# Graph layer on Trainium2: a regular group's node window goes from 128 to 64 nodes, and two of B's three bf16 parts share one matmul

### What does this kernel compute?

```python
h = jax.nn.relu(_ln(x @ W1 + b1, g1, bt1))
row, col = (edge_index[0], edge_index[1])          # src, dst
h_src = h[row]
ef = jnp.concatenate([h_src, h[col]], axis=1)
edge_weights = jax.nn.sigmoid(jax.nn.relu(ef @ We1 + be1) @ We2 + be2)[:, 0]
aggr = jax.ops.segment_sum(edge_weights[:, None] * h_src, col, num_segments=n)
gate = jax.nn.sigmoid(jnp.concatenate([h, aggr], axis=-1) @ Wg + bg)
h_new = gate * aggr + (1.0 - gate) * h
x_out = _layernorm(x + _ln(h_new, g2, bt2))
```

### Which lines change?

The window of a regular group is 64 nodes wide (NEAR). The load of B brings 64 rows: parts hi and lo side by side on partitions 0 to 63, part mid on partitions 64 to 127, in two transfers instead of one. The lane that the node numbers are compared with counts 0 to 63 twice, so each one-hot column has a one in both halves, and one 128-row matmul adds hi and mid, a second one adds lo (its other 64 rows are zero). ScalarE weighs 64 columns, TensorE's sums have 64 columns, VectorE adds 64. The parts lie in the table in the order hi, lo, mid. The fallback counts in windows of 64; some semaphores are renamed or merged.

```diff
+    NEAR = P // 2
+    NEARS = BLOCKS * P // NEAR
-        b_window = sb("b_window", [P, WINDOWS, 3, D], bf16)
+        b_window = sb("b_window", [P, WINDOWS, 2, D], bf16)
-        weighted = sb("weighted", [P, 2, TILES, P])
+        weighted = sb("weighted", [P, 2, TILES, NEAR])
-        ps_sum = psum[:, 4 * BANK:4 * BANK + P]
+        ps_sum = psum[:, 4 * BANK:4 * BANK + NEAR]
         def nodes_onehotT(eng, i, window):
-            return eng.tensor_scalar(onehotT[:, i, :, :].rearrange("p t n -> p (t n)"), node_bc[:, window, :], lane0[:, 0:1], None, ALU.is_equal)
+            return eng.tensor_scalar(onehotT[:, i, :, :].rearrange("p t n -> p (t n)"), node_bc[:, window, :], lane_near[:, 0:1], None, ALU.is_equal)
...
             for t in range(TILES):
-                for k in range(3):
-                    last = eng.matmul(ps_z[i][:, t, :], onehotT[:, i, t, :], b_window[:, window, k, :], start=(k == 0), stop=(k == 2))
+                eng.matmul(ps_z[i][:, t, :], onehotT[:, i, t, :], b_window[:, window, 0, :], start=True, stop=False)
+                last = eng.matmul(ps_z[i][:, t, :], onehotT[:, i, t, :], b_window[:, window, 1, :], start=False, stop=True)
...
-                last = eng.activation(weighted[:, i, t, :], of[:, t, :], ACT.Copy, scale=weight[:, i, t:t + 1])
+                last = eng.activation(weighted[:, i, t, :], of[:, t, 0:NEAR], ACT.Copy, scale=weight[:, i, t:t + 1])
...
-            return eng.tensor_tensor(aggrT[:, ds(first, P)], aggrT[:, ds(first, P)], ps_sum, ALU.add)
+            return eng.tensor_tensor(aggrT[:, ds(first, NEAR)], aggrT[:, ds(first, NEAR)], ps_sum, ALU.add)
...
+            def near_b(first, window, loaded):
+                of_near = b_table[ds(first, NEAR), :].rearrange("p (k f) -> p k f", k=3)
+                sp.dma_start(b_window[0:NEAR, window, :, :], of_near[:, 0:2, :]).then_inc(loaded, 16)
+                sp.dma_start(b_window[NEAR:P, window, 0, :], of_near[:, 2, :]).then_inc(loaded, 16)
...
-                sp.dma_start(b_window[:, window, :, :], b_table[ds(first, P), :].rearrange("p (k f) -> p k f", k=3)).then_inc(b_loaded[window], 16)
+                near_b(first, window, b_loaded[window])
                 sp.dma_start(node_bc[:, window, :], node_flat[0:1, ds(group * GE, GE)].to_broadcast([P, GE])).then_inc(b_loaded[window], 16)
...
             pool.memset(weighted[:, :, :, :], 0.0)
+            pool.memset(b_window[:, :, :, :], 0.0)
...
+            dve.tensor_scalar(lane_near[:, :], lane0[:, :], NEAR - 0.5, -float(NEAR), ALU.is_gt, ALU.mult).then_inc(chunk_cols_set, 1)
+            dve.wait_ge(chunk_cols_set, 2)
+            dve.tensor_tensor(lane_near[:, :], lane_near[:, :], lane0[:, :], ALU.add)
```

More of the change, by code:

```diff
@@ L242, in gnn_layer @@
         lane0 = sb("lane0", [P, 1])
+        lane_near = sb("lane_near", [P, 1])
         hi_sum = sb("hi_sum", [P, 2, BLOCKS], bf16)
@@ L262, in gnn_layer @@
         unit_weight = sb("unit_weight", [P, 2, 2])
-        shifts = sb("shifts", [P, BLOCKS + 1])
+        shifts = sb("shifts", [P, NEARS + 2])
         eps = sb("eps", [P, 1])
@@ L366, in gnn_layer @@
         slots_free = sem("slots_free")
-        pool_turn = sem("pool_turn")
         local_rows_stored = sem("local_rows_stored")
@@ L423, in gnn_layer @@
         pair_stored = sem("pair_stored")
-        norm_turn = sem("norm_turn")
+        turn_begun = sem("turn_begun")
         gate_psum = sem("gate_psum")
@@ L489, in windows_of @@
         def windows_of(r):
-            return [(r * 2 + j + 1) * 32 for j in range(2)]
+            return [(r * 2 + j + 1) * 48 for j in range(2)]
         def windows_at(eng, r, base):
-            return [eng.snap(r * 64 + (base * 2 + j + 1) * 32, min_val=32, max_val=64 * EDGE_ROUNDS) for j in range(2)]
+            return [eng.snap(r * 96 + (base * 2 + j + 1) * 48, min_val=48, max_val=96 * EDGE_ROUNDS) for j in range(2)]
         def absolute(g):
@@ L520, in spread_onehot @@
         def spread_onehot(eng, g_local, out_onehot):
-            return eng.tensor_tensor(out_onehot, iota.unsqueeze(1).to_broadcast([P, TILES, P]),
-                                     g_local.unsqueeze(2).to_broadcast([P, TILES, P]), ALU.is_equal)
+            for half in range(2):
+                last = eng.tensor_tensor(out_onehot[:, :, half * NEAR:(half + 1) * NEAR], iota[:, 0:NEAR].unsqueeze(1).to_broadcast([P, TILES, NEAR]),
+                                         g_local.unsqueeze(2).to_broadcast([P, TILES, NEAR]), ALU.is_equal)
+            return last
         def nodes_onehotT(eng, i, window):
-            return eng.tensor_scalar(onehotT[:, i, :, :].rearrange("p t n -> p (t n)"), node_bc[:, window, :], lane0[:, 0:1], None, ALU.is_equal)
+            return eng.tensor_scalar(onehotT[:, i, :, :].rearrange("p t n -> p (t n)"), node_bc[:, window, :], lane_near[:, 0:1], None, ALU.is_equal)
         def transpose_onehotT(eng, i):
@@ L718, in _ @@
             sp.dma_start(table[BLOCKS * P:(UNITS + 1) * P, :].rearrange("(b p) f -> p b f", p=P),
-                         weighted[:, 0, :, :].rearrange("p (b t) n -> p b (t n)", b=2)).then_inc(b_padded, 16)
+                         weighted[:, :, :, :].rearrange("p b t n -> p b (t n)")).then_inc(b_padded, 16)
             b_tab = b_table[0:BLOCKS * P, :].rearrange("(b p) (k f) -> p b k f", p=P, k=3)
@@ L820, in _ @@
             for j in range(WINDOWS):
-                sp.wait_ge(b_loaded[j], 32 * len(range(j, EDGE_GROUPS + B_AHEAD, WINDOWS)))
+                sp.wait_ge(b_loaded[j], 48 * len(range(j, EDGE_GROUPS + B_AHEAD, WINDOWS)))
             sp.wait_ge(more_set, 1)
-            any_more = sp.value_load(most_more[0:1, 0:1], min_val=0, max_val=BLOCKS)
+            any_more = sp.value_load(most_more[0:1, 0:1], min_val=0, max_val=NEARS)
             with sp.If(any_more > 0):
@@ L831, in _ @@
                 with sp.Fori(0, GROUPS) as g:
-                    n = sp.snap(done, min_val=1, max_val=GROUPS * BLOCKS)
+                    n = sp.snap(done, min_val=1, max_val=GROUPS * NEARS)
                     sp.wait_ge(more["aggr"], n)
@@ L835, in _ @@
                     first = sp.value_load(first_row[0:1, ds(g + LAG, 1)], min_val=0, max_val=BIG)
-                    last = sp.value_load(last_window[0:1, ds(g, 1)], min_val=2, max_val=BLOCKS)
+                    last = sp.value_load(last_window[0:1, ds(g, 1)], min_val=2, max_val=NEARS)
                     start = sp.value_load(from_row[0:1, ds(g, 1)], min_val=0, max_val=1)
                     with sp.Fori(start, last) as w:
-                        n = sp.snap(done, min_val=1, max_val=GROUPS * BLOCKS)
+                        n = sp.snap(done, min_val=1, max_val=GROUPS * NEARS)
                         sp.wait_ge(more["aggr"], n)
-                        at_node = sp.snap((first + w * P).with_bounds(min_val=0, max_val=BIG + P))
-                        sp.dma_start(b_window[:, 0, :, :], b_table[ds(at_node, P), :].rearrange("p (k f) -> p k f", k=3)).then_inc(more["b_loaded"], 16)
+                        at_node = sp.snap((first + w * NEAR).with_bounds(min_val=0, max_val=BIG + P))
+                        near_b(at_node, 0, more["b_loaded"])
                         sp.reg_add(done, done, 1)
@@ L867, in _ @@
                       allow_small_or_imprecise_dtypes=True).then_inc(consts_set, 1)
-            pool.iota(shifts[:, :], pattern=[[P, BLOCKS + 1]], base=0, channel_multiplier=0,
+            pool.iota(shifts[:, :], pattern=[[NEAR, NEARS + 2]], base=0, channel_multiplier=0,
                       allow_small_or_imprecise_dtypes=True).then_inc(consts_set, 1)
@@ L905, in gather_group @@
                 pool.wait_ge(slots_free, r * SLOTS + (k + 1))
-                pool.sem_inc(pool_turn, 1)
+                pool.sem_inc(turn_begun, 1)
                 for t in range(TILES):
@@ L920, in _ @@
             pool.wait_ge(more_set, 1)
-            any_more = pool.value_load(most_more[0:1, 0:1], min_val=0, max_val=BLOCKS)
+            any_more = pool.value_load(most_more[0:1, 0:1], min_val=0, max_val=NEARS)
             with pool.If(any_more > 0):
@@ L989, in middle @@
                 act.wait_ge(rest1_set, i + 1)
-                act.activation(b_parts[:, i % B_STEPS, :, 1, :], grid(b_f[:, i % 2, :]), ACT.Copy).then_inc(mid_set, 1)
+                act.activation(b_parts[:, i % B_STEPS, :, 2, :], grid(b_f[:, i % 2, :]), ACT.Copy).then_inc(mid_set, 1)
             for i in range(STEPS):
@@ L1120, in _ @@
             act.wait_ge(more_set, 1)
-            any_more = act.value_load(most_more[0:1, 0:1], min_val=0, max_val=BLOCKS)
+            any_more = act.value_load(most_more[0:1, 0:1], min_val=0, max_val=NEARS)
             with act.If(any_more > 0):
@@ L1125, in _ @@
                 with act.Fori(0, GROUPS) as g:
-                    last = act.value_load(last_window[0:1, ds(g, 1)], min_val=2, max_val=BLOCKS)
+                    last = act.value_load(last_window[0:1, ds(g, 1)], min_val=2, max_val=NEARS)
```

(35 more changed lines are left out.)

### What did one profiled run look like?

How to read it: one execution, slowest core, us unless ns; L and a number is a source line. 1 busy time by engine, 2 the same in 40 slices (tenths; PEclk the granted TensorE clock), 3 DMA queues, 4 the chain that set the end, 5 groups by cost and what they waited for, 6 DMA issues and landing times.

```text
span 1671.2 us, 45769 instructions
## 1 busy us (share of the span) xinstructions
PE 1266.1 (76%) x12304; PEld 1095.7 (66%) x12305; DVE 1296.6 (78%) x6314; ACT 791.3 (47%) x2648; POOL 1201.6 (72%) x1260
## 2 busy tenths in 40 slices
PE   7747888766777666665789788788888788788884
PEld 6635555544455555555688787787778787787783
DVE  7889998888888887876567777687777677777776
ACT  5633233322223232223466666566666556566663
POOL 4277777777777777777777777777777777777770
PEclk9979889899888888887899999999999989899996
DMA  7675555555555555555666666676666666667662
GB/s 187 205 209 154 153 153 156 152 149 149 151 150 151 151 150 151 151 150 152 186 206 202 184 196 197 182 205 191 186 204 190 201 183 196 194 187 204 184 201 51
DMA packets 218610, 290.63 MB, mean 174 GB/s; under 512 B 45658, under 2 KB 165806, under 8 KB 218258
## 3 DMA queue, kind: packets, MB, share of 16 engines
q0 software_dynamic: 59328, 162.08, 34.2%
q1 hardware_dynamic: 158132, 126.30, 26.8%
q10 hardware_dynamic: 992, 0.33, 0.1%
HBM read 272.29 MB, written 15.64 MB: 172 GB/s over the span
## 4 chain that ended last, share of the span: by engine, by line
POOL 46%; issue 20%; DVE 11%; DMA 10%; PE 8%; SPq 1%; ACT 1%; DVEq 1%; POOLq 1%; ACTq 0%
POOL region L908 46%; DMA parts<-slot_rows 5%; DMA region<-node_table,idx_stage 3%; PE psum L568 3%; PE psum L543 2%; DMA idx_stage<-src_idx 1%; DVE relu_dot L553 1%; DVE psum L548 1%; DVE onehotT L527 1%; DVE parts L585 1%; PE psum L598 0%; SPq L731 0%; DVEq L1587 0%; DVE parts L584 0%; PE psum L630 0%
## 5 line engine op out<-in xcount | busy, mean ns | idle before, releaser
L908 POOL DMA_INDIRECT region<-node_table,idx_stage x1236 | 1182.2, 956 | 408.9 <-issue 401.2
L568 PE MATMUL psum<-weighted,region 128*128 128x128 f32 x2488 | 387.7, 305 | 0.6 <-DVE aggrT L572 0.6
L543 PE MATMUL psum<-b_window,onehotT 128*128 128x128 bf16 x3708 | 288.6, 234 | 114.7 <-DVE onehotT L527 114.3
L558 ACT ACTIVATE weight<-score,be_bc 128x4 f32<-128x4 f32 x310 | 92.0, 297 | 579.7 <-DVE relu_dot L553 578.9
L562 ACT ACTIVATE weighted<-psum,weight 128x128 f32<-128x128 bf16 x1240 | 353.5, 368 | 16.2 <-PE psum L531 3.6
L568 PEld LDWEIGHTS psum<-weighted,region 128*128 128x128 f32 x2488 | 343.1, 214 | 0.7 <-ACT weighted L562 0.7
L543 PEld LDWEIGHTS psum<-b_window,onehotT 128*128 128x128 bf16 x3708 | 243.1, 105 | 131.6 <-issue 107.8
L553 DVE SCALAR_TENSOR_TENSOR relu_dot<-psum,we_bc 128x128 bf16<-128x128 f32 x1240 | 286.4, 287 | 12.4 <-DVE psum L548 1.3
L548 DVE TENSOR_TENSOR psum<-psum,region 128x512 f32<-128x512 f32 x310 | 213.6, 689 | 73.4 <-SPq L756 73.0
L590 PE MATMUL psum<-parts 128*128 128x500 bf16 (+2 forms) x340 | 111.3, 388 | 122.7 <-DVE parts L585 112.2
L598 PE MATMUL psum<-parts 128*128 128x256 bf16 x1176 | 199.7, 280 | 1.9 <-ACT weighted L562 1.8
(11 more groups left out here) (193 smaller groups left out, 1637.9 us busy)
## 6 DMA issues: line engine op xcount, KB each, us to landing
node_bc<-node_rows SPq DMA_DIRECT2D x312, 128.0 KB
b_window<-b_table SPq DMA_DIRECT2D x312, 96.0 KB
parts<-slot_rows SPq DMA_DIRECT2D x50, 512.0 KB
region<-node_table,idx_stage POOLq DMA_INDIRECT x1236
parts<-node_table SPq DMA_DIRECT2D x50, 128.0 KB
b_table<-parts SPq DMA_DIRECT2D x7, 672.0 KB, 5.8
node_table<-h_all SPq DMA_DIRECT2D x7, 448.0 KB, 3.2
node_table<-aggrT SPq DMA_DIRECT2D x7, 448.0 KB, 3.8
```

The lines of the kernel that those rows point to most:

```text
L543: last = eng.matmul(ps_z[i][:, t, :], onehotT[:, i, t, :], b_window[:, window, k, :], start=(k == 0), stop=(k == 2))
L568: last = eng.matmul(ps_sum, ring[:, slot * TILES + t, D:2 * D], weighted[:, i, t, :], start=(t == 0), stop=(t == TILES - 1))
L908: pool.indirect_dma_start(out=ring[:, k * TILES + t, :], out_offset=None, in_=table[:, :], in_offset=bass.IndirectOffsetOnAxis(ap=idx_stag ...
```

### What were the times without the change?

| | |
|---|---|
| time, median of 3 (lowest to highest) | 1675.4 us (1673.53 to 1678.15) |
| profiled execution: its time, its span | 1673.16 us, 1671.2 us |
| busy: PE, PEld, DVE, ACT, POOL | 76%, 66%, 78%, 47%, 72% |
| chain that ended last | POOL 46%, issue 20%, DVE 11%, DMA 10%, PE 8% |
| mean granted clock of TensorE | 0.90 of full speed |

### What happened to the run time?

Change in run time: +1.9%.

| | before | after |
|---|---|---|
| time, median of 4 (lowest to highest) | 1675.25 us (1673.53 to 1678.15) | 1708.41 us (1699.62 to 1715.13) |
| ratio to before, 95% interval | | 1.0193 (1.0144 to 1.0242) |
| profiled execution: time, span | 1673.16, 1671.2 us | 1708.91, 1707.1 us |
| mean granted clock of TensorE | 0.90 | 0.81 |

The change made the kernel 1.9% slower.

What follows compares the result with a forecast made beforehand. GpSimd's gathers were taken to bound the kernel, so work removed elsewhere gains nothing there; only 2 us behind the last gather goes: 1675.4 - 2 = 1673.4 us, range 1666 to 1678 with 8 chances in 10.

Steps and rivals of the forecast that it cites:

- SyncE gets one more transfer to issue per group, some 0.35 us of 5.05, which it can bear: SyncE's issuing in the regular groups: one added transfer takes some 0.35 us of each 5.05 us group, without slowing the kernel.
- GpSimd sets the pace: In the 309 regular groups, GpSimd's 1236 gathers set the pace: 1.26 us per gather, 5.05 us per group.
- the other engines cost GpSimd at most some 15 us: Between first and last gather: back-to-back gathers fill 1545 of 1560 us, leaving some 15 us at most to other engines.
- Removed work that isn't on the path becomes idle time: On TensorE: removing about 90 us of B matmuls and perhaps half the sums' 388 us only makes it idle.
- Perhaps half of the sums' 388 us: TensorE's sums in the regular groups: the change takes away perhaps half of their 388 us.
- The gain of 2 us behind the last gather: In the 37 us after the last gather: shorter sums, weighing and B matmuls together save 2 us.
- 1.3 of those 2 us: In the chain after the last gather: two sums of 1.81 and 0.96 us lose about 1.3 us.
- The rival named as strongest: GpSimd's 1236 instructions get 0.03 us longer each through disturbance, adding 37 us: 1712 us; slower by over 0.3% given 0.10.

### Why was the prediction wrong?

Forecast were 1673.4 us (1666 to 1678), no measurable change; measured were 1708.41 us against 1675.25, ratio 1.0193 (1.0144 to 1.0242).

**The main cause.** The changed kernel loads B's window by two transfers instead of one. SyncE spends 0.96 us more of its instruction stream per regular group on that, and once per unit this stands in front of its load of the next unit's slot rows. That load is part of a closed loop (slot rows land, VectorE's one-hots, TensorE's matmuls and sums, SyncE, next load), which went from 16.96 to 17.57 us a turn. With B's window loaded by one transfer again (part mid left out) and all the narrow work kept, the kernel took 1674.91 us at 16.96 us a turn; with both transfers kept and only the unit's loads moved ahead of the group's window transfers, 1674.71 us at 16.88 us a turn; the kernel before with nothing but a second transfer took 1720.05 us, and with two more register reads of 0.55 us each on SyncE and no transfer at all, 1731.01 us.

**The step that failed: "SyncE gets one more transfer to issue per group, some 0.35 us of 5.05, which it can bear".** The prediction priced the second transfer at 0.35 us of a group's 5.05 and put its effect on the time at nothing. It failed in size, since the trace shows 1.82 us from the window's first transfer to the slot rows where there had been 0.86 us (medians over the 50 places 1.81 and 0.87): the second transfer brings its address arithmetic and lengthens the issues beside it (0.48, 0.47 and 0.59 us where 0.34 and 0.43 stood). It failed more in kind: a share of the period is a test for throughput, and SyncE did have room: before, it waited 518 us for gathers and 309 us for sums. What counted was latency inside a loop. The trace of before had the row that names it, VectorE waiting 123.4 us in 44 waits for slot rows.

**"GpSimd sets the pace" was right, but the distance to the next limit was never asked.** The gathers at 0.95 plus 0.30 us did fill 1545 of 1560 us in the kernel before. From this the prediction rightly took that the other engines cost GpSimd at most some 15 us. That limits what less work elsewhere can gain and says nothing of what more work can cost. The loop of the units lay just below GpSimd's pace: in the stage with units SyncE already waited 218 us for the sums, beside 234 us for the gathers. With it 0.61 us longer a turn, 29.9 us over 49 turns, GpSimd ran out of index lists and free slots (waits of 26.7 and 12.0 us, 4.1 and 3.7 before), and the stretch from its first to its last gather grew by 26.2 us; 6.8 us more came behind the last gather.

**"Removed work that isn't on the path becomes idle time" was right.** The changed kernel with one transfer for the window had a ratio to the kernel before of 0.9996 (0.9982 to 1.001): without the second transfer, the narrowing is worth nothing that was measured.

**"Perhaps half of the sums' 388 us" was wrong.** TensorE's sums took 409.4 us with 64 columns, 387.7 us with 128. Where the clock was high a group's eight matmuls took 1.11 us before and 1.06 us after, with 0.97 us of weight loads beneath them in both. One such group before (start us, us):

```profile
1206.73 0.97 PEld L568 LDWEIGHTS psum<-weighted,region 128*128 128x128 f32 x8
1206.79 1.11 PE L568 MATMUL psum<-weighted,region 128*128 128x128 f32 x8
```

and one after:

```profile
1249.08 0.97 PEld L572 LDWEIGHTS psum<-weighted,region 128*128 128x128 f32 x8
1249.13 1.06 PE L572 MATMUL psum<-weighted,region 128*128 128x64 f32 x8
```

Half the streamed columns and a time almost unchanged fit a pace set by the weights (128 columns of gathered rows), which the change left as they were. That the total even rose goes with the lower granted clock: with 128 columns given back in the changed kernel it was 387.9 us, at a clock of 0.89.
**The gain of 2 us behind the last gather didn't show in the changed kernel.** The stretch from the last gather's start to the end was 45.2 us, 38.5 before. The ground for 1.3 of those 2 us was wrong, as the sums hardly got shorter. With the window in one transfer the stretch was 36.6 us, 1.9 less than before, but the first gather also started 2.65 us later and the total stayed. These are single traced executions, and what the 1.9 us come from isn't shown.

**The rival named as strongest, a longer GpSimd instruction at 1712 us, came near the measured time by another way.** The gather's mean stayed at 956 ns. Nor was it TensorE's clock: giving TensorE its third B matmul and its 128 columns of sums back in the changed kernel raised the granted clock from 0.81 to 0.89 and left the time at 1708.29 us.

The Trainium skill, page "Trainium Kernel Development and Optimization", section "Key Constraints", says that transfers issued from different queues share the same DMA engines, so that spreading them saves only the sequencer's issue time. In this kernel exactly that time was what cost; whether another queue would carry the second transfer for free wasn't tried.

Open: the kernel before with two transfers (1720.05 us) was some 12 us above the changed kernel. The intervals of their ratios overlap (1.0219 to 1.0344 and 1.0144 to 1.0242), so this may be scatter; if it isn't, the narrower ScalarE and VectorE operations or the smaller transfer can be the reason, and no run separates them. The average turn grew by less than the time added (by 0.61 for 0.96 us with the second transfer, by 1.01 for 1.10 us with the two register reads). The median turn grew from 17.1 to 18.3 us with the change. Turns of the kernel before that GpSimd paced, and that had slack, would explain the smaller average; this isn't shown. The first gather started 3.0 us later in the changed kernel. It did so by 2.0 to 3.8 us in every other kernel here too, also in those that took as long as before and in those without the change's setup operations; the cause isn't known.

### What carries over to other kernels?

A queue's idle time says what it can carry, not what a longer instruction stream costs: look where in its program order the added issue falls, and what waits behind it. When one engine is back to back and sets the pace, ask how far below lies the next loop (single-buffered loads first), since a small addition there can make it the pace. Where a loop goes through a queue, put the load that the loop waits for ahead of those that have groups of lead; here that alone took back the 33 us (1708.41 to 1674.71 us).

### What did the runs show of the hardware?

The mean granted clock went with TensorE's work and not with the kernel's time. All executions with TensorE's smaller work (two B matmuls per tile, 64 columns of sums) had 0.81 to 0.84: those of the changed kernel, of the one with one transfer and of the one with the unit's loads moved. All with its former work had 0.88 to 0.91, whether the kernel took 1675 or 1731 us. TensorE with a third of the B matmuls removed was busy longer, 1318.9 us against 1266.1 us. These are the windows of the stretch 150 to 760 us before (us, busy us of PE, PEld, DVE, ACT and POOL with instruction counts, granted clock, DMA share, GB/s):

```profile
150.00:760.00 610.00, 435.88 (x3629) 330.86 (x3628) 515.58 (x2364) 178.24 (x620) 462.55 (x485) 0.86 0.55 151
```

and after:

```profile
150.00:760.00 610.00, 473.71 (x3146) 352.94 (x3145) 509.67 (x2360) 151.73 (x620) 462.25 (x486) 0.72 0.52 141
```

With 13% fewer matmuls TensorE was busy 9% longer, at a mean clock of 0.72 instead of 0.86, that is, for more of the time at the lower of its two levels (1.2 and 2.4 GHz). GpSimd's busy time is the same, and nothing was lost in this stretch.

The other surprise is the cost of a transfer on the issuing queue. On SyncE the issue of one of the window's transfers took 0.34 to 0.59 us in the median of its line. The second transfer added not 0.35 but 0.96 us of issuing to a group. It was the same where only the split was made and the bytes of data stayed: in the kernel before with two transfers the halves took 0.48 and 0.47 us, where the whole had taken 0.34, and the load of node numbers behind them 0.59, where it had taken 0.43.
